# Edges sorted by tail tile and then head tile in quads, tail rows picked by one-hot matmuls, and a head pass that gathers quads with running maxima

## The edit

The sort key becomes the tail tile and then the head tile. The edges of one such pair of tiles fill quads, records of 4 edges that stand together, so that 412,500 edges take at most 110,328 quads and the orders have 960 columns of 128 quads (3,840 columns of edges, in 120 chunks of 8 quad columns). In the sort, VectorE also makes one-hots for the sums of squared weights, TensorE adds those sums, and both work out where each quad stands in the head order. Each pass then has two phases. In the tail phase TensorE fetches the tail rows by bf16 one-hots from a node table that stays in SBUF in three bf16 pieces, and they are written to DRAM as quads of 264 floats. In the head phase GpSimd gathers quads (1,056 bytes each), a column of 128 quads per indirect DMA. The one-hots of both orders are built once, stored, and loaded again in the hops. The maxima are running ones over the quads of a head's place: logits are spread over 128 lanes by a matmul, masked, reduced, scanned, and sent back to the edges by one-hots; the accumulator is rescaled by a factor when it is added to. The head's terms are fetched by one-hots from a table in three bf16 pieces.

The core of the diff, with indentation cut; p is 0 in the first layer and 1, 2 in the hops:

```diff
+R = 4
+MOST_QUADS = (EDGES + NT * NT * (R - 1)) // R
+CH = 8
+QG = -(-(MOST_QUADS // P + NT) // (2 * CH)) * 2 * CH
+CHUNKS = QG // CH
+QUADS = QG * P
+COLS = QG * R
+CCOLS = CH * R
+RING = 4
+assert (MOST_QUADS + NT * (P - 1)) // P < QG and CHUNKS % RING == 0
+ASK = -(-QG // RANK_ROUNDS)
...
-def gather_round0(i):
-    for k in range(DEPTH):
-        grp = DEPTH * i + k
-        pool.wait_ge(idx_ready[0], grp + 1)
-        at_least(pool, scaled[0], grp - DEPTH + 1)
-        pool.sem_inc(lot_begun, 1)
-        for s in range(GROUP):
-            g.indirect_dma_start(
-                out=rows[k][:, s * D:(s + 1) * D], out_offset=None, in_=xn_d,
...
-            for s in range(GROUP):
-                indirect.indirect_dma_start(
-                    out=rows[k][:, s * ROW:(s + 1) * ROW], out_offset=None, in_=hop_d,
-                    in_offset=bass.IndirectOffsetOnAxis(ap=idx_c[:, g * GROUP + s:g * GROUP + s + 1], axis=0),
-                ).then_inc(gathered[p][k], 16)
...
+for n in range(QG):
+    g.indirect_dma_start(
+        out=hrec[:, n * 4 * R:(n + 1) * 4 * R], out_offset=None, in_=quads,
+        in_offset=bass.IndirectOffsetOnAxis(ap=idx_r[:, n:n + 1], axis=0)).then_inc(hrec_in, 16)
+def head_phase(p):
+    for u in range(2):
+        pool.wait_ge(t_out[u], 16 * TAIL_ROUNDS * (p + 1))
+    def one(m, i, u):
+        pool.wait_ge(idx_c_ready, (CHUNKS + 1) * p + m + 1)
+        if not first(m, RING):
+            pool.wait_ge(g_mm, QG * p + CH * (m - 3))
+        pool.sem_inc(lot_begun, 1)
+        for n in range(CH):
+            g.indirect_dma_start(
+                out=gin[u * CH + n], out_offset=None, in_=rows_d,
+                in_offset=bass.IndirectOffsetOnAxis(ap=idx_c[u % 2][:, n:n + 1], axis=0)).then_inc(gathered[u], 16)
+    ring_loop(pool, one, 0)
+for p in range(3):
+    head_phase(p)
...
+    def load(c, i, u):
+        if p == 0:
+            at_least(sp, t_built, c - 1)
+            sp.dma_start(tail_raw[u], tl_d[bass.ds(c * CCOLS, CCOLS), :].rearrange("c p -> (c p)")
+                         .unsqueeze(0).to_broadcast([P, CHW])).then_inc(t_raw_in[u], 16)
+        else:
+            sp.wait_ge(t_mm, QG * p + CH * (c - 1))
+            sp.dma_start(tail_oh[p][u], toht_d[bass.ds(c * P, P), :]).then_inc(t_oh_in[u], 16)
+    def store(c, u):
+        if p == 0:
+            sp.wait_ge(t_built, c + 1)
+            sp.dma_start(toht_d[bass.ds(c * P, P), :], tail_oh[0][u]).then_inc(t_oh_out[u], 16)
+        else:
+            sp.wait_ge(t_pt, CHUNKS * (p - 1) + c + 1)
+        sp.wait_ge(t_evac, QG * p + CH * (c + 1))
+        sp.dma_start(rows_d[bass.ds(c * CH * P, CH * P), :].rearrange("(g p) w -> p g w", p=P),
+                     tail_out[p][u].rearrange("p (g w) -> p g w", w=RW)).then_inc(t_out[u], 16)
+    def one(i):
...
+def squares(grp, b):
+    at_least(dve, sq_mm, grp - 1)
+    by_value(oh_hl[b], hl_bf, grp * GROUP, P)
+    by_value(oh_i[b], i_bf, grp * GROUP, NT).then_inc(sq_oh, 1)
+    dve.wait_ge(sq_oh, grp + 1)
+    for n in range(3):
+        ins = v.tensor_tensor(
+            oh_w[b][:, n * GROUP * NT:(n + 1) * GROUP * NT].rearrange("p (c s) -> p c s", s=GROUP),
+            oh_i[b].rearrange("p (c s) -> p c s", s=GROUP),
+            w_piece[n][:, bass.ds(grp * GROUP, GROUP)].unsqueeze(1).to_broadcast([P, NT, GROUP]), ALU.mult)
+    ins.then_inc(sq_ready, 1)
...
+    def head_max(m, n, u):
+        dve.wait_ge(c_mm, GB + CH * m + n + 1)
+        dve.wait_ge(mask_ready, GB + CH * m + n + 1)
+        if n == 0 and not first(m, 2):
+            dve.wait_ge(scan_step, scan_at(p, m - 2, 2))
+        at_least(dve, c_max, GB + CH * m + n if not (is_int(m, 0) and n == 0) else 0)
+        dve.sem_inc(dve_begun, 1)
+        v.tensor_tensor_reduce(out=junk_max, in0=banks[2 + n % 2][:, 0:R * P], in1=mask[n % 4], scale=1.0,
+                               scalar=2 * NEG, op0=ALU.add, op1=ALU.max,
+                               accum_out=group_max[u % 2][:, n:n + 1]).then_inc(c_max, 1)
...
+    def weigh(m, n, u):
+        grp = CH * m + n
+        if n == 0:
+            dve.wait_ge(ex_done, CB + m + 1)
+            dve.wait_ge(hl_c_ready, CB + m + 1)
+        at_least(dve, g_mm, GB + grp - 1 if not first(m, 1) or n > 1 else 0)
+        for r in range(R):
+            ins = v.tensor_scalar(oex[n % 2 * R + r], iota_row[:], hl_c[u % 2][:, n * R + r:n * R + r + 1],
+                                  expo[u % 2][:, n * R + r:n * R + r + 1], ALU.is_equal, ALU.mult)
+        ins.then_inc(oex_ready, 1)
+    def add(m, n, u, tiles):
+        grp = CH * m + n
+        dve.wait_ge(g_mm, GB + grp + 1)
+        if n == 0:
+            dve.wait_ge(fade_done, CB + m + 1)
+        at_least(dve, added, GB + grp if not (is_int(m, 0) and n == 0) else 0)
+        to = acc[:, bass.ds(tiles[n] * W0, W0)]
+        if p == 0:
+            v.tensor_copy(max_of[:, bass.ds(tiles[n], 1)], run_max[u][:, n + 1:n + 2])
+        v.scalar_tensor_tensor(to, to, fade[u % 2][:, n:n + 1], banks[5 + n % 2][:, 0:W0],
+                               ALU.mult, ALU.add).then_inc(added, 1)
...
-    def chunk_heads_as_rows(c, g):
-        grp = CHUNK_GROUPS * c + g
-        at_least(pe, oht_ready[p], grp - 1)
-        for s in range(GROUP):
-            ins = t.transpose(banks[4 + g % 2][:].bitcast(BF16)[:, s * P:(s + 1) * P],
-                              hl_c[:, g * GROUP + s:g * GROUP + s + 1].to_broadcast([P, P]), identity_bf[:])
-        ins.then_inc(hlb_ready[p], 1)
...
-            ins = t.matmul(banks[b][:, s * RELS:(s + 1) * RELS], oh_t[b][:, s * P:(s + 1) * P],
-                           p_tab[:, bass.ds(tiles[s] * RELS, RELS)], start=True, stop=True)
...
+def tail_phase(p):
+    width = D if p == 0 else XW
+    table = xs0 if p == 0 else xs
+    def one(i):
+        for u in range(2):
+            c = 2 * i + u
+            tiles = load_tiles(tail_tile, c)
+            if p == 0:
+                pe.wait_ge(t_built, c + 1)
+            else:
+                pe.wait_ge(t_oh_in[u], 16 * (TAIL_ROUNDS * (p - 1) + i + 1))
+            for n in range(CH):
+                grp = CH * c + n
+                at_least(pe, t_evac, QG * p + grp - 3)
+                if p:
+                    at_least(pe, t_sel, QG * (p - 1) + grp - 3)
+                for r in range(R):
+                    for k in range(3):
+                        ins = t.matmul(banks[n % 4][:, r * width:(r + 1) * width],
+                                       tail_oh[p][u][:, (n * R + r) * P:(n * R + r + 1) * P],
+                                       table[:, bass.ds(tiles[n] * (3 * width) + k * width, width)],
+                                       start=k == 0, stop=k == 2)
+                ins.then_inc(t_mm, 1)
+def head_phase(p):
+    GB, CB, RB = QG * p, CHUNKS * p, CHUNKS // RING * p
+    def terms(m, n, u, tiles):
+        zb = QG // 2 * (p - 1)
+        at_least(pe, z_sel, zb + CH // 2 * m + n - 1)
+        for gr in (2 * n, 2 * n + 1):
+            for r in range(R):
+                for k in range(3):
+                    ins = t.matmul(banks[n % 2][:, ((gr % 2) * R + r) * RELS:((gr % 2) * R + r + 1) * RELS],
+                                   head_oh[u][:, (gr * R + r) * P:(gr * R + r + 1) * P],
+                                   php[:, bass.ds(tiles[gr] * (3 * RELS) + k * RELS, RELS)],
+                                   start=k == 0, stop=k == 2)
+        ins.then_inc(z_mm, 1)
+    def logit_rows(m):
+        pe.wait_ge(lg_step, lg_at(p, m + 1, 0))
+        if not first(m, 1):
+            pe.wait_ge(rows_in, CB + m)
+        pe.sem_inc(pe_begun, 1)
+        for r in range(R):
+            ins = t.transpose(banks[7][:].bitcast(BF16)[0:3 * CH, r * P:(r + 1) * P],
+                              lg_piece[:, r * 3 * CH:(r + 1) * 3 * CH], identity_bf[:])
+        ins.then_inc(rows_mm, 1)
+    def spread(m, n, u):
+        if n == 0:
+            pe.wait_ge(rows_in, CB + m + 1)
+        at_least(pe, c_max, GB + CH * m + n - 1)
+        pe.sem_inc(pe_begun, 1)
+        t.matmul(banks[2 + n % 2][:, 0:R * P], pick[:, n * P:(n + 1) * P], lg_rows[u % 2][:],
+                 start=True, stop=True).then_inc(c_mm, 1)
+    def to_edges(m, u):
+        k = 2 if p == 0 else 1
+        pe.wait_ge(scan_step, scan_at(p, m, 6))
+        if not first(m, 1):
+            pe.wait_ge(ex_step, ex_at(p, m - 1, 1))
+        for gr in range(CH):
+            for r in range(R):
+                e, oh = gr * R + r, head_oh[u][:, (gr * R + r) * P:(gr * R + r + 1) * P]
+                ins = t.matmul(banks[4][:, 3 * k * e:3 * k * e + 3], oh,
+                               max_piece[u % 2][:, 3 * gr:3 * gr + 3], start=True, stop=True)
+                if p == 0:
+                    ins = t.matmul(banks[4][:, 3 * k * e + 3:3 * k * e + 6], oh,
+                                   rgp[:, bass.ds((m * CH + gr) * 3, 3)], start=True, stop=True)
+        ins.then_inc(e_mm, 1)
+    def sums(m, n, i, u):
+        grp = CH * m + n
+        if n == 0:
```

(198 more changed lines are left out.)

1742 lines of the change are left out of this document (879 added, 863 removed).

## The computation

```python
def layer0(x, edge_attr, beta, eps, row, col):          # col/row also have one loop edge per node
    sq = segment_sum(edge_attr * edge_attr, row)
    ea = edge_attr / maximum(sqrt(sq), 1e-12)[row]      # loops: 1
    xn = x / maximum(norm(x), 1e-12)
    alpha = beta[0] * ea_f
    ex = exp(alpha - segment_max(alpha, row_f)[row_f])
    a = ex / (segment_sum(ex, row_f)[row_f] + 1e-16)
    return (1.0 + eps[0]) * xn + segment_sum(a[:, None] * xn[col_f], row_f)

def layer1(emb, relation_emb, fc_w, fc_b, head, tail, edge_type):
    rel_e = relation_emb[edge_type]                     # 50 relations
    for _ in range(2):
        h = concatenate([emb[head], emb[tail]]) @ fc_w.T + fc_b
        e = leaky_relu(sum(h * rel_e, axis=-1), 0.2)
        ex = exp(e - segment_max(e, head)[head])
        w = ex / segment_sum(ex, head)[head]
        emb = segment_sum(emb[tail] * w[:, None], head) + emb
        emb = emb / maximum(norm(emb), 1e-12)
    return emb

h = maximum(layernorm(x), 0); x = x + layer0(h, ...)
h = maximum(layernorm(x), 0); x = x + layer1(h, ...)
```

## Baseline

| What | Value |
|---|---|
| median of 3 runs | 18905.5 us (18902.46 to 18910.41) |
| the profiled execution | 18929.94 us, span 18928.2 us |
| busy PE (matmul) / PEld (weight load) | 12208.8 us (65%) / 11412.5 us (60%) |
| busy DVE / ACT / POOL | 9584.5 us (51%) / 3398.9 us (18%) / 13077.1 us (69%) |
| mean granted TensorE clock, in shares of full speed | 0.519 |
| DMA | 1068.07 MB, mean 56 GB/s |
| chain that ended last | POOL 52%, issue 30%, DMA 6%, PE 5%, DVE 4% |

### Profiler output for the unedited kernel

One profiled execution on the slowest core, in us unless ns is written; L12 is line 12 of the kernel. 1 busy time (PEld: TensorE's weight loads), 2 busy tenths in 40 slices (PEclk: granted clock), 3 DMA queues, 4 the chain that ended last, 5 costly groups with the idle time before them and its releaser, 6 DMA issues.

```text
span 18928.2 us, 258346 instructions
## 1 busy us (share of the span) xinstructions
PE 12208.8 (65%) x63013; PEld 11412.5 (60%) x63014; DVE 9584.5 (51%) x29399; ACT 3398.9 (18%) x12188; POOL 13077.1 (69%) x13238
## 2 busy tenths in 40 slices
PE   8877777777133333333337777787765777787775
PEld 6666666666133333333337777777765777777775
DVE  7766666666622222222235555555544555555554
ACT  0111111111111111111101111121111111121111
POOL 0377777777277777777737777777764777777774
PEclk9755555555555555555555555555555555555555
DMA  0000000000111111111133333333343333333334
GB/s 28 1 2 2 2 2 2 2 2 2 36 25 25 25 25 25 25 25 25 25 69 103 102 103 101 102 102 103 102 89 76 102 103 101 103 102 103 102 102 83
DMA packets 1513398, 1068.07 MB, mean 56 GB/s; under 512 B 1206051, under 2 KB 1243683, under 8 KB 1511587
## 3 DMA queue, kind: packets, MB, share of 16 engines
q0 software_dynamic: 422912, 552.71, 14.0%
q1 hardware_dynamic: 1089700, 505.15, 10.1%
HBM read 799.49 MB, written 257.43 MB: 56 GB/s over the span
## 4 chain that ended last, share of the span: by engine, by line
POOL 52%; issue 30%; DMA 6%; PE 5%; DVE 4%; DVEq 1%; POOLq 1%; ACT 0%; SPq 0%; ACTq 0%
POOL arena L552 33%; POOL arena L534 17%; DMA sorted_records<-arena 5%; PE bank L1321 3%; POOL sorted_records L518 2%; PE bank L1414 1%; PE bank L1448 0%; DMA arena<-hop_table,idx_c 0%; DVE arena L833 0%; DVE arena L830 0%; DVE arena L824 0%; POOLq L518 0%; PE bank L1442 0%; DVE arena L826 0%; DVEq L72 0%
## 5 line engine op out<-in xcount | busy, mean ns | idle before, releaser
L552 POOL DMA_INDIRECT arena<-hop_table,idx_c x6656 | 6608.6, 993 | 2589.4 <-issue 2033.8
L1414 PEld LDWEIGHTS bank<-arena 128*128 128x128 f32 x19968 | 4536.6, 333 | 0.1
L1414 PE MATMUL bank<-arena 128*128 128x65 f32 (+1 forms) x19968 | 4515.5, 406 | 0.0
L518 POOL DMA_INDIRECT sorted_records<-arena x3232 | 3156.7, 977 | 1685.5 <-issue 861.8
L534 POOL DMA_INDIRECT arena<-xn_table,idx x3328 | 3305.7, 993 | 1355.1 <-issue 1013.5
L1475 PE MATMUL bank<-arena 128*128 x13312 | 2998.3, 416 | 302.0 <-DVE arena L1144 302.0
L1410 PE MATMUL bank<-zeros_wide,zeros_bf 128*128 128x264 bf16 x2496 | 1033.3, 414 | 3345.3 <-issue 2770.0
L1475 PEld LDWEIGHTS bank<-arena 128*128 128x128 f32 x13312 | 2933.8, 333 | 336.4 <-issue 336.4
L658 ACT ACTIVATE arena<-arena 128x64 f32<-128x64 f32 x6656 | 1679.3, 335 | 5921.1 <-DVE arena L1155 5873.5
L1410 PEld LDWEIGHTS bank<-zeros_wide,zeros_bf 128*128 128x128 bf16 x2496 | 462.2, 185 | 3486.5 <-issue 2881.1
L1369 PE MATMUL bank<-arena 128*128 128x98 f32 x6464 | 1848.6, 441 | 350.2 <-DVE arena L809 350.2
(11 more groups left out here) (262 smaller groups left out, 11587.5 us busy)
## 6 DMA issues: line engine op xcount, KB each, us to landing
gathered_rows<-arena SPq DMA_DIRECT2D x832, 256.0 KB, 3.2
arena<-gathered_rows SPq DMA_DIRECT2D x832, 256.0 KB
arena<-hop_table,idx_c POOLq DMA_INDIRECT x6656
arena<-xn_table,idx POOLq DMA_INDIRECT x3328, 2.5
sorted_records<-arena POOLq DMA_INDIRECT x3232, 2.1
hop_table<-arena SPq DMA_DIRECT2D x28, 448.0 KB, 3.0
sorted_records<-arena SPq DMA_DIRECT2D x1, 6656.0 KB, 17.1
arena<-sorted_records SPq DMA_DIRECT2D x1, 6656.0 KB, 18.4
```

Of the source, the lines that this page charges most:

```text
L518: g.indirect_dma_start(out=sorted_d, out_offset=bass.IndirectOffsetOnAxis(ap=dest8[k][:, s:s + 1], axis=0), in_=rec8[k][:, 4 * s:4 * s + 4 ...
L552: indirect.indirect_dma_start(out=rows[k][:, s * ROW:(s + 1) * ROW], out_offset=None, in_=hop_d, in_offset=bass.IndirectOffsetOnAxis(ap=id ...
L1414: ins = t.matmul(in_window(window, tiles[s], first, n, width), one_hot[:, s * P:(s + 1) * P], right[:, s * W0:s * W0 + width], start=False ...
```

## Measured

Run time went up by 15.3%.

The new kernel takes 21798.14 us (median of 4 runs, 21790.57 to 21803.77), against 18905.38 us of the kernel before: a ratio of 1.153, with a 95% interval of 1.151 to 1.155. It is slower by 2.9 ms.

A forecast was written before the change was run, and what follows sets the result against it. The prediction took TensorE at the low clock of 0.50 to set the end once GpSimd's gathers left the path: sort 5.4, first layer 5.3 and two hops of 6.2 ms sum to 23.1 ms, range 21,200 to 25,400 us.

The forecast's parts named there:

- Slower, at about 23.1 ms, within 21.2 to 25.4: Whole kernel: GpSimd's queue leaves the path and TensorE sets the end; slower had a chance of 0.90.
- Narrow bf16 matmuls at 0.113 us each: TensorE's one-hot products: a narrow matmul seems paced by its weight load, about 0.113 us per bf16 one.
- 0.6 ms for the coupling at the chunk ends: Each hop: chunk ends couple TensorE with VectorE's short chained steps, adding 0.6 ms to 5.3 ms of TensorE work.
- The sort grows by 0.55 ms: Sort: added operations bring VectorE to 10.7 us a group of 8 columns; the stage grows from 4.85 to about 5.4 ms.
- The first layer costs about the same as before: First layer: tail phase 1.7 ms, head phase 3.4 ms and 0.2 ms of node work, against 4.9 ms before.
- The other side: a clock of 1.0 and 18.6 ms: TensorE regains the 1.0 clock, its 5.3 ms halve, VectorE sets head phases; about 18.6 ms; faster had 0.09.

## Afterwards

### Why the prediction was right, and where its terms were off

**The main cause.** The new kernel takes 21,798 us instead of 18,905 because it moves work from GpSimd, whose queue was only a little longer than TensorE's work, to TensorE, adds more than it removes, and puts part of it into a phase of its own, during which no gather runs in the hops. Before, the first hop kept TensorE busy for 3,297 us of 4,250. With half of the hops' gathers left out of the kernel before, the kernel took 17,702 us instead of 18,916, and the gathering part of a hop fell from 4.46 to only 3.82 ms, with TensorE busy for 89% of it: 0.6 ms a hop was all that this cut in gathers could give. In the new kernel the head phase of a hop takes 3.92 ms, about that wall, and the tail phase in front of it, which didn't exist before, takes 1.1 ms. That TensorE's work, and not the amount of VectorE's, sets the head phases of the hops is shown by two changes to the new kernel. With their sums made in one bf16 pass instead of float32, the kernel took 20,284 us (1.51 ms less). With three quarters of VectorE's weighted one-hots left out, it took 21,812 us (no less). The sort is the other large part, 1.2 ms: with the new sums of squared weights left out of it, on both engines, the kernel took 20,886 us (0.91 ms less).

**Slower, at about 23.1 ms, within 21.2 to 25.4.** The direction, and the reason for it (GpSimd leaves the path and TensorE sets the end), held. The time was 1.3 ms under the forecast and inside the range. The terms were off in opposite ways: the two hops together took 2.1 ms less than forecast, the sort 0.65 ms more and the first layer 0.1 ms more. So a part of the closeness is luck. With the sort at the forecast 5.4 ms instead of the measured 6.05, the kernel would have taken about 21.15 ms, an estimate from these stages, and that is just below the range.

**Narrow bf16 matmuls at 0.113 us each.** This step failed. It took half of a float32 instruction (0.226 us at both 50 and 65 columns) as the pace of a bf16 weight load. In the new kernel, with the clock at 0.50, the 50-column products for the heads' terms take 0.052 us each (1196.2 us for 23,040) and the 3-column products 0.041 us (476.9 us for 11,520). At a clock of 0.86 the 114-column ones of a tail phase take 0.067 us (767.1 us for 11,520). The float32 sums take 0.242 us an instruction. The groups of TensorE in the new kernel:

```profile
L1698 PE MATMUL bank<-arena 128*128 128x65 f32 x23040 | 5568.3, 424 | 76.1 <-issue 49.7 <-DVE arena L1327 25.8
...
L1650 PE MATMUL bank<-arena 128*128 x23040 | 1196.2, 219 | 737.9 <-issue 694.7 <-DMA arena<-head_one_hots 39.0 <-DVE arena L1259 3.5
...
L1684 PE MATMUL bank<-max_piece,arena 128*128 128x3 bf16 x11520 | 476.9, 167 | 512.2 <-DVE max_piece L1305 511.8
```

The Trainium skill, "TensorE: Matmul & The Clock Gate", section "Weight-path perf modes", says that the fast weight load is on for 128 weights of a type other than float32. The trace agrees in its direction: a weight load of the float32 sums took 0.333 us in its median, one of the bf16 terms 0.120 us and one of the tail phases 0.098 us. Two other prices were too low: a spread of 512 columns took 0.58 us (1662.7 us for 2,880) and not 0.45, and a float32 product 0.483 us and not 0.452. So a hop's TensorE work came to about 3.8 ms (785 us in its tail phase and 3,016 in its head phase) and not 5.3, and a hop to 5.2 ms and not 6.2.

**0.6 ms for the coupling at the chunk ends.** The kind was right, the size too small: TensorE stands still for 23% of a head phase, 0.88 ms in 3,870 us, and for another 0.36 ms in 1,150 us of a tail phase. In the head phase 0.35 ms of it stand in front of the first terms of a chunk, where no engine that the profile shows holds TensorE and the code loads tile numbers into its registers. No run leaves these loads out, so the cause of that part is open.

**The sort grows by 0.55 ms.** It grew by 1.20. The forecast let VectorE's five added operations bring it from 7.0 to 10.7 us of work a group of 8 columns, where a group took 10.2 us. As a bound of VectorE that was right: with TensorE's strided reads gone, VectorE is busy for 92% and the last scatter of the sort starts at 5.47 ms. But from 10.2 to 10.7 us is only 0.2 ms in 404 groups, and the rest of the 0.55 ms had no term. The forecast took no note of how TensorE reads. The squares' matmul takes its 294 columns at steps of 16 bytes, and it needed 0.54 us, 1.85 ns a column, where the same one read side by side needed 0.24 us; with that one change the kernel took 21,211 us (0.59 ms less). A row of the kernel before had the price, the histogram's matmul with 98 columns at the same step:

```profile
L1321 PE MATMUL bank<-arena 128*128 128x98 bf16 x3232 | 614.3, 361 | 16.2 <-DVE arena L745 16.2
```

That is 0.19 us each with the clock at 1.00, 1.94 ns a column. The Trainium skill, "SBUF — State Buffer", section "Door 1: The DMA port swizzle", speaks of 16-byte lines in which consecutive accesses run at full bandwidth, and of a penalty for each access that goes on to a new line; the measured fall from 0.54 to 0.24 us agrees.

**The first layer costs about the same as before.** Forecast 5.3 ms against 4.9; it took 5.4. The tail phase was set by its transfers as thought (busy share of the DMA engines 0.98, 1.1 ms), but it took 1.1 ms and not 1.7. The head phase took 3.76 ms and not 3.4, 31 us a chunk, and the time around the two phases was 0.5 ms and not 0.2. In the head phase VectorE's chain to the logits is a larger part than in the hops: TensorE waits for its result for 1,045 us, 8.7 us a chunk, and with the sums in one bf16 pass this phase lost 0.40 ms where a hop's lost 0.58.

**The other side: a clock of 1.0 and 18.6 ms.** The forecast named this way to a faster kernel: TensorE gets the 1.0 clock again. A part of it came. In the tail phases of the hops the granted clock rose to 0.86, and in the sort to 0.67. In the head phases it stayed at 0.50, the lower level, with TensorE busy for 77% in the hops and holes at the chunk ends, and it stayed there also when the float32 sums were made in bf16. What would lift the clock in them wasn't tried.

### What to carry to other kernels

Before work is moved off the engine that sets the end, read the busy time of the engine that is to take it, in that stage: the gain ends at the second wall, here after 0.6 ms of a 4.46 ms hop, and work that is added to that wall counts against the gain. A phase that has to end before the next begins (here 1.1 ms to fetch rows by one-hots) is paid beside the wall, not under it. Take the cost of a matmul from a row with its own type and its own step between elements; neither the float32 rows nor the side-by-side ones priced the new products.

### What the runs showed of the hardware

- Narrow bf16 matmuls with 128 x 128 weights (3 to 114 columns) ran at 0.041 to 0.067 us each in the new kernel. Float32 instructions of the same weights ran at 0.242 us, two for each product. Read as the upper halves of the float32 values, at 4-byte steps, the 65-column product took 0.100 us (1150.5 us for 11,520), in lots of four, against 0.483 us.
- A bf16 moving operand at 16-byte steps cost 1.85 to 1.94 ns a column. The granted clock didn't pace it: the 294-column ones started 0.52 us apart both at 0.50 and at 1.00, where the same ones read side by side started 0.25 and 0.13 us apart.
- 3.1 MB a chunk of loads and stores in lots of about 1 MB, beside 6.7 MB of indirect gathers, kept the DMA engines busy for 98% at 342 GB/s over 1.1 ms.
